# One kernel, three edits: 32-column tiles in attention, earlier weights in the experts, a ring of four buffers in the scan

## The diff under test

Attention: `QC = AUG = 32`. Each matmul of the maxima, of the scores and of the transposed maxima is split into matmuls with 32-column weights that write 32 partitions each (four, or three for the 96 rows of the transposed maxima). Operands, columns streamed and semaphore counts stay as they were.

Experts: W_up and the biases are loaded in `moe_choose`, into tiles that live through the whole `moe`; the identity is the one already there. SP's loads of W_down wait until the first turn's four gathers have landed. POOL's first gathers stand ahead of its two memsets. The down projection does all its 43-row matmuls first, then the 128-row ones, k outside j, so that the first half of the result is complete after half of the matmuls and not after three quarters.

Scan: the decays are written by ACT into the ring `hs` of four buffers and the states over them; dA is gone. ACT's unit k waits for POOL's k-4; DVE waits for ACT and PE only. `due` lays the last 64 diagonal blocks over 14 units (59 to 72) and not 13. `BY_DVE` is empty, so `product` and the semaphore `weighed_dve` are never used.

```diff
@@ moe_choose
                 sp.dma_start(xn_dram..., Srow[:, :, :]).then_inc(s_stored, 16)
+                sp.wait_ge(v_loaded, 64)
+                for dst, src in inner:
+                    sp.dma_start(dst, src).then_inc(inner_loaded, 16)
                 if passing:
-                    sp.wait_ge(v_loaded, 64)
...
                 sp.wait_ge(s_stored, 16)
+                sp.wait_ge(inner_loaded, 16 * len(inner))
@@ moe_ffn, sync
-                sp.dma_start(ident[:, :], consts["ident"]).then_inc(ident_loaded, 16)
-                sp.dma_start(bu[:, :, :]..., bup).then_inc(bu_loaded, 16)
-                sp.dma_start(bu_hi[HI:HI + FR, :], bup[0:FR, :]).then_inc(bu_loaded, 16)
+                sp.wait_ge(g_loaded[0], 16 * HT)
                 for e in range(E):
-                    if e % GS == 0:
-                        sp.dma_start(wup[:, e // GS, :, :], Wup...[e // GS]).then_inc(wup_loaded[e // GS], 16)
@@ moe_ffn, gpsimd
-                for u in range(2):
-                    pool.memset(mid[u][:, FT - 1, :], 1.0).then_inc(ones_ready, 1)
...
-                for n in range(AHEAD):
+                gather(0)
+                for u in range(2):
+                    pool.memset(mid[u][:, FT - 1, :], 1.0).then_inc(ones_ready, 1)
+                for n in range(1, AHEAD):
                     gather(n)
@@ moe_ffn, tensor, down
                     for j in range(2):
                         for k in range(2):
                             lo, c = HI * k, slice(j * P, (j + 1) * P)
                             wd = wdn_hi[lo:lo + FR + 1, e, :] if k else wdn[0:FR + 1, e, FT - 1, :]
-                            pe.matmul(outer(n)[k][:, j * D:(j + 1) * D], mid[u][...], wd, start=True, stop=False)
-                        for k in range(2):
+                            pe.matmul(outer(n)[k][:, j * D:(j + 1) * D], mid[u][...], wd, start=(j == 0), stop=False)
+                    for k in range(2):
+                        for j in range(2):
                             t = 2 * k + j
                             for f in range(FT - 1):
-                                ... stop=(f == FT - 2))
-                            if j == 1:
-                                ins.then_inc(down_ready, 1)
+                                ... stop=(j == 1 and f == FT - 2))
+                        ins.then_inc(down_ready, 1)
@@ attention, tensor (maximum, parts and score alike)
+QC = AUG
-                        ins = pe.matmul(psM[:, place[u] + c:place[u] + c + r], qst[g % HG][0:SK, x, j * P:(j + 1) * P],
-                                        kst[g % HG][0:SK, x, c:c + r], start=True, stop=True)
+                        for m in range(0, P, QC):
+                            ins = pe.matmul(psM[m:m + QC, place[u] + c:place[u] + c + r],
+                                            qst[g % HG][0:SK, x, j * P + m:j * P + m + QC],
+                                            kst[g % HG][0:SK, x, c:c + r], start=True, stop=True)
@@ mamba_scan
+    RING = 4
+    BY_DVE = ()
-        dA = [a.sb(f"dA{k}", [P, L]) for k in range(2)]
-        hs = [a.sb(f"hs{k}", [P, L]) for k in range(2)]
+        hs = [a.sb(f"hs{k}", [P, L]) for k in range(RING)]
+        def pool_count(b, k):
+            return WEIGHED0 + BY_POOL * b + k + 1 - sum(d <= k for d in BY_DVE)
-            return 60 + ((n - 2 * NB) * NC + c) // 5
+            return 59 + ((n - 2 * NB) * NC + c) * 14 // (2 * NB * NC)
@@ mamba_scan, scalar
-                            act.wait_ge(scanned, SCANNED0 + UPB * b + k - 1)
-                            act.activation(dA[k % 2][:, :], dlt[j % 2][:, q % NB, :], ACT.Exp,
+                            was = (k - RING) % UPB
+                            back = 0 if k >= RING else 1
...
+                                act.wait_ge(weighed, pool_count(b, was) - BY_POOL * back)
+                            act.activation(hs[k % RING][:, :], dlt[j % 2][:, q % NB, :], ACT.Exp,
                                            scale=aneg[:, k:k + 1]).then_inc(dA_ready, 1)
-                            for n, c in BLOCKS[k + UPB]:
+                            for i, (n, c) in enumerate(BLOCKS[k + UPB]):
+                                if n >= 3 * NB and i == 0:
+                                    act.wait_ge(dB_ready, UPB * b + 1)
                                 block_(n, c, u)
@@ mamba_scan, vector
-                        dve.wait_ge(weighed, WEIGHED0 + UPB * b + k - 1)
                         dve.wait_ge(dA_ready, UPB * b + k + 1)
                         dve.wait_ge(dB_ready, UPB * b + k + 1)
-                        dve.tensor_tensor_scan(hs[k % 2][:, :], dA[k % 2][:, :], psB[s][:, :], 0.0, ALU.mult,
+                        dve.tensor_tensor_scan(hs[k % RING][:, :], hs[k % RING][:, :], psB[s][:, :], 0.0, ALU.mult,
                                                ALU.add).then_inc(scanned, 1)
@@ mamba_scan, gpsimd
-                        pool.tensor_tensor(hc[NB * (g % 2) + r][:, :], hs[k % 2][:, :], ct[:, g, :], ALU.mult).then_inc(weighed, 1)
+                        pool.tensor_tensor(hc[NB * (g % 2) + r][:, :], hs[k % RING][:, :], ct[:, g, :], ALU.mult).then_inc(weighed, 1)
```

More of the change, by code:

```diff
@@ L1458, in parts @@
                     pe.wait_ge(m_used, free[u])
-                    pe.matmul(psM[0:PARTS * GH * LT, place[u]:place[u] + P], mp[:, :, :].rearrange("p k n -> p (k n)"),
-                              identb[:, :], start=True, stop=True).then_inc(m_ready, 1)
+                    for m in range(0, PARTS * GH * LT, QC):
+                        ins = pe.matmul(psM[m:m + QC, place[u]:place[u] + P],
+                                        mp[:, :, :].rearrange("p k n -> p (k n)")[:, m:m + QC],
+                                        identb[:, :], start=True, stop=True)
+                    ins.then_inc(m_ready, 1)
                 def maxima(s):
@@ L1475, in score @@
                     for x in range(c):
-                        ins = pe.matmul(psE[s % NE][:, x * (q1 - q0):(x + 1) * (q1 - q0)],
-                                        kst[g % HG][0:SK + PARTS, x0 + x, kt * P:(kt + 1) * P],
-                                        qst[g % HG][0:SK + PARTS, x0 + x, q0:q1], start=True, stop=True)
+                        for m in range(0, P, QC):
+                            ins = pe.matmul(psE[s % NE][m:m + QC, x * (q1 - q0):(x + 1) * (q1 - q0)],
+                                            kst[g % HG][0:SK + PARTS, x0 + x, kt * P + m:kt * P + m + QC],
+                                            qst[g % HG][0:SK + PARTS, x0 + x, q0:q1], start=True, stop=True)
                     ins.then_inc(e_ready, 1)
@@ L2263, in mamba_scan, with dve_count @@
         BEFORE = 1
+        BY_POOL = UPB - len(BY_DVE)
+        def pool_count(b, k):
+            return WEIGHED0 + BY_POOL * b + k + 1 - sum(d <= k for d in BY_DVE)
+        def dve_count(b, k):
+            return len(BY_DVE) * b + sum(d <= k for d in BY_DVE)
         def place(n, u):
@@ L2273, in due @@
                 return 56 + c // 4
-            return 60 + ((n - 2 * NB) * NC + c) // 5
+            return 59 + ((n - 2 * NB) * NC + c) * 14 // (2 * NB * NC)
         BLOCKS = [[(n, c) for n in range(NS) for c in range(NC) if due(n, c) == k] for k in range(2 * UPB)]
+        assert all(n < 3 * NB or m >= 3 * NB for at in BLOCKS for (m, c), (n, d) in zip(at, at[1:]))
         BY_ACT = 2
@@ L2452, in sums @@
                     g = G % NQ
[L2453 removed]
+                    pe.wait_ge(weighed, pool_count(b, NB * G + NB - 1))
+                    if any(NB * G <= d < NB * (G + 1) for d in BY_DVE):
+                        pe.wait_ge(weighed_dve, dve_count(b, NB * G + NB - 1))
                     if g == 0:
```

54 lines of the change are left out of this document (30 added, 24 removed).

## The computation

```python
x = x + 0.5 * moe(layernorm(x))          # 8 experts, each takes its top 1,024 tokens; 256 -> 682 -> 256
x = x + attention(layernorm(x))          # 16 heads of 16, causal softmax
x = x + 0.5 * moe(layernorm(x))
x = x + 0.5 * channel_mix(layernorm(x))
x = x + mamba(layernorm(x))              # 512 inner channels, 16 states each, scan over 1,024 steps
x = x + 0.5 * channel_mix(layernorm(x))
# the experts
G, idx = top_k(softmax(x @ Wr + br).T, 1024)
mid = silu(x[idx] @ W_up[group] + b_up); y = y.at[idx].add(G * (mid @ W_down + b_down))
# the scan, for each channel d and state n
state = exp(delta * A) * state + delta * B * u ;  y = sum_n state * C
```

## The kernel as it stood

| | |
|---|---|
| median of 3 runs | 4580.02 us (4579.53 to 4584.09) |
| the profiled execution | 4578.64 us, span of the core 4576.9 us |
| mean granted TensorE clock | 0.941 |
| busy share: PE, DVE, ACT, POOL | 87%, 67%, 51%, 52% |
| experts, first and second `moe` (first instruction to the next stage's first) | 180.7 to 546.8 us, 1980.9 to 2347.7 us |
| attention (PE's first and last matmul start) | 780.3 to 1734.4 us |
| scan (first to last product on POOL) | 2943.9 to 4209.7 us |

### Profiler output for the unedited kernel

The page is one execution under the profiler, slowest core; times in us unless marked ns, Lnnn a source line. Parts: engine busy times, 40 slices in busy tenths (PEclk is TensorE's granted clock), DMA queues, the critical chain, the costliest instruction groups (busy, mean ns, idle before and its releaser), DMA issues. The chain is left out here.

```text
span 4576.9 us, 118852 instructions
## 1 busy us (share of the span) xinstructions
PE 3981.2 (87%) x49552; PEld 2526.1 (55%) x49552; DVE 3057.2 (67%) x5402; ACT 2329.0 (51%) x3872; POOL 2370.9 (52%) x1536
## 2 busy tenths in 40 slices
PE   4499788999999997479979799699999999997799
PEld 2366454333333334246647444487788778886577
DVE  6411255888888875731146476699999899997575
ACT  2122143677777772022235477667777776763233
POOL 1154444222222224024423255499999999998454
PEclk7799898999999998689989999899999999998899
DMA  7333367565666546233332376533333333342662
GB/s 211 115 52 52 82 230 213 82 94 94 94 93 95 95 80 218 76 110 53 50 70 83 137 279 246 189 90 97 102 99 87 102 101 96 96 100 88 248 225 79
DMA packets 339597, 549.36 MB, mean 120 GB/s; under 512 B 55489, under 2 KB 239201, under 8 KB 339041
## 3 DMA queue, kind: packets, MB, share of 16 engines
q1 hardware_dynamic: 285552, 467.46, 38.6%
q0 software_dynamic: 24576, 34.10, 4.6%
q10 hardware_dynamic: 28912, 40.02, 2.4%
HBM read 335.69 MB, written 212.32 MB: 120 GB/s over the span
## 5 line engine op out<-in xcount | busy, mean ns | idle before, releaser
L2542 POOL TENSOR_TENSOR s_hc<-s_hs,s_ct 128x1024 f32<-128x1024 f32 x512 | 1214.7, 2386 | 64.6 <-DVE s_hs L2521 49.6
L2521 DVE TENSOR_TENSOR_SCAN s_hs<-s_dA,s_psB 128x1024 f32<-128x1024 f32 x512 | 1168.5, 2286 | 98.9 <-PE s_psB L2445 26.2
L2445 PE MATMUL s_psB<-s_diag,s_duT 128*32 128x128 f32 x32768 | 966.0, 274 | 72.6 <-DVE s_hs L2521 45.0
L2445 PEld LDWEIGHTS s_psB<-s_diag,s_duT 128*32 128x32 f32 x32768 | 913.6, 110 | 174.2 <-issue 90.3
L1392 DVE CUSTOM_DVE_ANT_0 a_masked<-a_psM,k_later 128x1024 f32<-128x1024 f32 (+7 forms) x1024 | 724.7, 750 | 145.8 <-PE a_psM L1450 143.1
L1374 ACT ACTIVATE a_wt<-a_psE 128x512 f32<-128x512 f32 (+1 forms) x1216 | 625.0, 579 | 268.6 <-PE a_psE L1476 259.1
L2386 ACT ACTIVATE s_dA<-s_dlt,s_aneg 128x1024 f32<-128x1024 f32 x512 | 587.8, 1148 | 340.8 <-DVE s_hs L2521 334.5
L1353 POOL TENSOR_SCALAR_AFFINE_SELECT a_wt<-a_wt 128x512 f32<-128x512 f32 x256 | 162.3, 634 | 693.3 <-ACT a_wt L1374 693.3
L2366 ACT ACTIVATE s_diag<-s_ident,s_bt 128x128 f32<-128x128 f32 x956 | 317.6, 388 | 13.4 <-ACT s_ys L2375 13.4
L1450 PE MATMUL a_psM<-a_kst,a_qst 96*128 96x512 bf16 (+3 forms) x1152 | 306.1, 330 | 14.8 <-DVE a_mx L1392 10.8
L1476 PE MATMUL a_psE<-a_qst,a_kst 99*128 99x512 bf16 (+3 forms) x1152 | 308.7, 329 | 6.7 <-ACT a_wt L1374 6.4
(11 more groups left out here) (368 smaller groups left out, 6193.6 us busy)
## 6 DMA issues: line engine op xcount, KB each, us to landing
s_dlt<-dd SPq DMA_DIRECT2D x128, 512.0 KB
a_qst<-qs SPq DMA_DIRECT2D x144, 128.0 KB
a_kst<-ks SPq DMA_DIRECT2D x144, 128.0 KB
yd<-s_ys ACTq DMA_DIRECT2D x33, 512.0 KB
vs<-a_va ACTq DMA_DIRECT2D x32, 512.0 KB, 3.6
zsd<-s_zs SPq DMA_DIRECT2D x32, 512.0 KB, 2.7
ucd<-s_uc SPq DMA_DIRECT2D x8, 2048.0 KB, 10.3
dd<-s_dl SPq DMA_DIRECT2D x32, 512.0 KB, 3.6
```

Of the source, the lines that this page charges most:

```text
L2445: ins = pe.matmul(psB[s][DG * m:DG * (m + 1), c * P:(c + 1) * P], duT[j % 2][:, c, DG * r:DG * (r + 1)], diag[:, place(NB * g + m, u), c, ...
L2521: dve.tensor_tensor_scan(hs[k % 2][:, :], dA[k % 2][:, :], psB[s][:, :], 0.0, ALU.mult, ALU.add).then_inc(scanned, 1)
L2542: pool.tensor_tensor(hc[NB * (g % 2) + r][:, :], hs[k % 2][:, :], ct[:, g, :], ALU.mult).then_inc(weighed, 1)
```

## Timing with the edit

Change in run time: -1.3%.

The changed kernel takes 4519.6 us (median of 6 runs, 4506.5 to 4535.7) against 4582.9 (4579.5 to 4585.7) for the kernel before in the same session: ratio 0.9865, 95% interval 0.9844 to 0.9885. It is 63 us faster, where 103 were forecast: the sign and the range (4443 to 4533) hold, and the time is 43 us above the forecast. The profiled span is 4519.9 us.

The account below looks back on a forecast made before the run. PE was taken to bound the experts and attention, and PE, DVE and POOL nearly tied in the scan. Attention 36, scan 48 and experts 19 make 103 us off 4580: 4477 us, range 4443 to 4533.

Parts of the forecast that it names:

- Attention, what goes: Attention: one matmul shape throughout removes 0.09 and 0.15 us at each of 384 value blocks, 92 us of PE.
- Attention, what comes: Attention: 3,072 matmuls become 12,288; groups of four take at least 118 ns, costing PE 39 us at narrow widths.
- (a): Attention rival: four abreast don't hide their weight loads, 74 us more, 4533 us in all; chance 0.12.
- (d): Attention rival, scores and maxima: the sequencer can't issue that many pairs, so slower, 4740 at 66 ns a pair; chance 0.05.
- Attention, the share that comes through: Attention: two thirds of PE's net 53 us shorten the run, 36 us (15 to 60), given DVE 85% and ACT 71% busy.
- Rival (c): Attention: only 10 of PE's 53 us come through, as PE waits for DVE and ACT; 4503 us; chance 0.10.
- wrong if the mean clock is under 1.00: Attention: a sign that the forecast is wrong, PE's mean clock under 1.00, as in the scan at 0.99.
- The scan: Scan: four buffers cut the DVE-POOL loop; POOL bounds at 2.36 us a unit plus 10 us of stalls, 48 us off.
- rival (b): Scan: a tie stays through PE's stalls or POOL's pace, 15 us instead of 48, 4510; chance 0.15, shared with another rival.
- The experts: Both expert stages: earlier gathers, down products' order and earlier end save 9.7 us each, 19 us in all (11 to 23).
- The start: Expert stages: first gathers no longer wait behind memsets or share queues with W_down, 4.8 us sooner a stage.
- the tail: End of each expert stage: the first half's result comes earlier, so the last adds end 1.9 us sooner.

Follow-up runs that it names:

- paced_both: Changed kernel with attention's head loads spread out and the scan's step-size loads cut from 512 KB into 128 KB pieces, spread too: 4464.3 us, 0.9738 to the kernel before.

## Looking back

### Why the prediction was right in sign and 43 us too low

**Attention, what goes: right.** 0.09 and 0.15 us a block are gone as said.

**Attention, what comes: wrong, by all of its 39 us.** A group of four of 128 columns takes 55 ns in the changed kernel, 13.8 ns a pair, where I took 118 from the two rows. Neither was a floor of issue that holds here: the scan's pairs were bound by their columns (26.5 ns against 26.7), and what makes L549's pairs take 33 ns stays open. A group of 256 takes 108, of 384 162, of 512 215 to 220: columns alone set the time. The load time by the Trainium skill (TensorE: Matmul & The Clock Gate, LDWEIGHTS), an estimate of 107 ns for four loads of 32 columns that the prediction weighed, does not show either: at 55 ns a group it is no bound. Rivals (a) and (d) fall with it.

**Attention, the share that comes through: the step that failed.** PE was relieved of about 92 us, not 53, and 19 came through instead of 36. The "two thirds" looked only at DVE and ACT. What it left out was that PE could be stopped by its own instruction fetch. With the head loads spread, 45.5 us come through, half of 92. Rival (c), DVE and ACT as a limit, has a share in the other half, but not shown for all of it: PE is busy 907 us of the stage before and 838 with the loads spread, 69 less, and its waits for DVE and ACT grew from 38 to 60 us. The 23 us between 92 and 69 stand as busy time and stay open; a wait shorter than the overlap of two matmuls doesn't show as idle. The sign of "wrong if the mean clock is under 1.00" was the right one to name: it was 0.97.

**The scan: mechanism right, size missed for one cause.** The ring cut the loop: DVE waits for POOL no more, and POOL's starts stand 2.345 us apart (median), against 2.36 forecast and 2.41 before. 512 x 2.345 = 1201. The products took 1251 from the first start to the last, so the stalls are 50 us and not 10. I looked for what was left on ACT; it is PE, which rival (b) named with its 94%, at the price of 33 us. The forecast's reason against it, 2.26 us a unit, left it 0.1 us of slack a unit, which a gap of 1 to 3 us needs 10 to 30 units to win back; its own already had PE at 1187 / 512 = 2.32. With the loads spread the stage takes 1246.7 against 1294.9 before, 48.2 us. That it meets the forecast is partly luck: about 15 us of stalls stand against the 10 I allowed, a shorter period makes up for them, and it took the spread loads, which the forecast did not have.

**The experts: right, too small.** The start gave 5.75 instead of 4.8:

```profile
180.34 1.23 POOL L712 DMA_INDIRECT m1f_g<-table,m_slots  x1 [111.56 <-POOLq L76]
...
187.18 1.97 PE L805 MATMUL m1f_psT<-m_ident,m1f_g 128*128 128x128 f32 x8 [9.70 <-DMA m1f_g<-table,m_slots]
```

6.84 us from gather to transposes, 12.59 in the earlier trace rows. The order gave 0.40 us a turn instead of 0.2, 6.4 instead of 3: in the earlier trace rows the first outer block of each round trip costs a change of shape going in and one coming back, and I counted one. From the first transposes to PE's last matmul 5.6 of it came through (339.2 to 333.6 us), and the rest of the 13.3 is 1.9, the tail, as said. 27 against 19.

**The sum.** 27 + 19 + 12 is the table's gain; with the two spreadings 27 + 47 + 48 = 122, and the medians of paced_both and of the kernel before in its session are 118 apart; in its trace the stage ahead of attention took 5.5 us more than before.

### What to carry to other kernels

When an engine is given more and smaller instructions, count its instruction blocks too: how many microseconds a block lasts at the new pace, against how long the largest burst of data loads keeps all DMA queues full. Cut such loads into pieces that drain between two fetches; here it cost no time that a run shows and was worth nearly as much as the change that made it needed. And an engine at 94% beside the bound has no slack: each of its stalls goes into the total, so a price for a removed loop must name what the second engine's stalls then cost.
